# The transposition of the maxima at another place of each attention unit, and the reciprocals in four pieces

### Which function is being tuned?

```python
q_r = (x @ Wq_rope).reshape(b, s, N_HEADS, ROPE)
k_r = x @ Wk_rope
scores = (jnp.einsum('bqhd,bkhd->bhqk', q_c, k_c) + jnp.einsum('bqhd,bkd->bhqk', q_r, k_r)) / scale
attn = jax.nn.softmax(scores, axis=-1)
out = jnp.einsum('bhqk,bkhd->bqhd', attn, v_c)
```

### Which lines change?

The transposition of the maxima moves on TensorE from the head of the step to behind P.V, and it writes into the first bank of the scores instead of the bank that it shared with P.V. For that it waits for the exponentials that read this bank. P.V no longer waits for the -maximum, but the scores do. On VectorE the -maximum moves from the head of the step to behind the copy of P.V. The reciprocal of the softmax sums, one instruction over 256 columns at the end of step 7, becomes four over 64 columns each: one in step 7 ahead of the query subtractions, two in step 0 ahead of the copy of P.V, one in step 1. The division, its low half and the store move one step later each.

```diff
-        PVO, TR = AUX[:, 0:S], AUX[0:8, S:S + P]
+        PVO, TR = AUX[:, 0:S], ST[0][0:8, 0:P]
...
-        def invert_terms(dve, i):
-            dve.wait_ge(o["terms_in"], i * 16)
-            nc.vector.reciprocal(terms[:, NV, :], terms[:, NV, :]).then_inc(o["recip"], 1)
+        def invert_terms(dve, i, n):
+            if n == 0:
+                dve.wait_ge(o["terms_in"], i * 16)
+            part = terms[:, NV, TS // 4 * n:TS // 4 * (n + 1)]
+            nc.vector.reciprocal(part, part).then_inc(o["recip"], 1)
...
-            pool.wait_ge(o["recip"], i - 1)
+            pool.wait_ge(o["recip"], i * 4 - 4)
...
-            if k == 3 and from_turn(i, 2):
+            if k == 4 and from_turn(i, 2):
                 store_settled(sp, i)
...
-            if k == 1 and from_turn(i, 2):
+            if k == 2 and from_turn(i, 2):
                 divide_terms(pool, i)
-            if k == 2 and from_turn(i, 2):
+            if k == 3 and from_turn(i, 2):
                 low_terms(pool, i)
...
-            if active(i, k, 2):
-                wait_unit(pe, m["maxed"], i, k, 2, 4, 4)
-                wait_unit(pe, m["pv_out"], i, k, 6, 1, 1)
-                nc.tensor.transpose(TR, MXS[:, k % 2, :], ident[:, :]).then_inc(m["max_t"], 1)
...
                 wait_unit(pe, m["pv_out"], i, k, 6, 1, 1)
-                wait_unit(pe, m["neg_max"], i, k, 2, 1, 1)
                 for kt in range(2):
...
                 last.then_inc(m["pv"], 1)
+            if active(i, k, 2):
+                wait_unit(pe, m["maxed"], i, k, 2, 4, 4)
+                wait_unit(pe, m["exps"], i, k, 4, 2, 1)
+                nc.tensor.transpose(TR, MXS[:, k % 2, :], ident[:, :]).then_inc(m["max_t"], 1)
...
                 wait_unit(pe, m["q_low"], i, k, 3, 1, 1)
+                wait_unit(pe, m["neg_max"], i, k, 2, 1, 1)
                 for b in range(2):
...
-            if active(i, k, 2):
-                wait_unit(dve, m["max_t"], i, k, 2, 1, 1)
-                wait_dma(dve, row_in, i, k, 4, 16)
-                nc.vector.tensor_scalar(NM[:, k % 2, :], TR, -1.0, LIFT, ALU.mult, ALU.add).then_inc(m["neg_max"], 1)
...
                 reduces((0, 1))
+            if k == 0 and from_turn(i, 2):
+                for n in (1, 2):
+                    invert_terms(dve, i - 1, n)
             if active(i, k, 5):
...
                 nc.vector.tensor_copy(OSB[:, (k - 5) % G, :], PVO).then_inc(m["pv_out"], 1)
+            if active(i, k, 2):
+                wait_unit(dve, m["max_t"], i, k, 2, 1, 1)
+                wait_dma(dve, row_in, i, k, 4, 16)
+                nc.vector.tensor_scalar(NM[:, k % 2, :], TR, -1.0, LIFT, ALU.mult, ALU.add).then_inc(m["neg_max"], 1)
             if active(i, k, 1):
                 reduces((2, 3))
+            if k == 1 and from_turn(i, 2):
+                invert_terms(dve, i - 1, 3)
+            if k == 7 and from_turn(i, 1):
+                invert_terms(dve, i, 0)
             if active(i, k, 0):
...
-            if k == 7 and from_turn(i, 1):
-                invert_terms(dve, i)
...
+            for n in (1, 2, 3):
+                invert_terms(dve, TURNS, n)
             dve.sem_inc(sc["low"], NT)
```

### What did one profiled run look like?

The page is one execution under the profiler, slowest core; times in us unless marked ns, Lnnn a source line. Parts: engine busy times, 40 slices in busy tenths (PEclk is TensorE's granted clock), DMA queues, the critical chain, the costliest instruction groups (busy, mean ns, idle before and its releaser), DMA issues.

```text
span 2796.9 us, 55183 instructions
## 1 busy us (share of the span) xinstructions
PE 2699.3 (97%) x16052; PEld 2118.1 (76%) x16052; DVE 1634.1 (58%) x2805; ACT 1617.1 (58%) x1984; POOL 1577.6 (56%) x1228
## 2 busy tenths in 40 slices
PE   7999999978999999999999999999999998799999
PEld 5878888855777777777777777777777776688887
DVE  7772223166777777777777777777777773322221
ACT  3331222165777777777777777777777784121221
POOL 2441000035788888888888888878888885630000
PEclk9999999988999999999999999999999998899999
DMA  3212000044333433433333333333333335510000
GB/s 132 57 57 64 15 15 15 1 169 161 86 87 90 96 86 89 96 86 90 96 87 91 95 87 91 94 88 91 93 89 92 92 91 184 168 36 15 15 15 16
DMA packets 128841, 224.97 MB, mean 80 GB/s; under 512 B 31121, under 2 KB 57745, under 8 KB 128146
## 3 DMA queue, kind: packets, MB, share of 16 engines
q1 hardware_dynamic: 126674, 220.07, 29.9%
q10 hardware_dynamic: 2112, 4.19, 0.4%
HBM read 103.55 MB, written 52.43 MB: 56 GB/s over the span
## 4 chain that ended last, share of the span: by engine, by line
PE 68%; DVE 4%; issue 3%; ACT 2%; DMA 2%; POOL 1%; DVEq 0%; SPq 0%; ACTq 0%; POOLq 0%
PE psum L55 13%; PE psum L56 13%; PE psum L57 13%; PE psum L1228 10%; PE psum L1288 7%; PE psum L1287 7%; PE psum L1267 4%; DVE MXS L1329 1%; PE psum L1245 1%; DVE X L1345 1%; ACT X L1314 1%; DMA XTL<-att_n 0%; DVE X L1347 0%; DMA exq<-X 0%; ACT VA L918 0%
## 5 line engine op out<-in xcount | busy, mean ns | idle before, releaser
L1174 POOL TENSOR_TENSOR PL<-PB,PH 128x1024 f16<-128x1024 f32 x512 | 1086.6, 2143 | 316.5 <-ACT PH L1305 312.8
L1329 DVE TENSOR_REDUCE MXS<-psum 128x2 f32<-128x512 f32 x1024 | 654.1, 678 | 2.5 <-PE psum L1228 2.4
L1305 ACT CAST PH<-PB 128x1024 f16<-128x1024 f32 x512 | 535.8, 1047 | 46.9 <-ACT PB L1302 5.2
L1302 ACT ACTIVATE PB<-psum 128x1024 f32<-128x1024 f32 x512 | 523.0, 1022 | 10.3 <-PE psum L1288 3.9
L1288 PE MATMUL psum<-X,K 128*128 128x512 f32 x1024 | 407.8, 398 | 0.0
L55 PE MATMUL psum<-XAH,WRH 128*128 128x512 f32 x1024 | 405.2, 396 | 2.6 <-DVE VREST L795 2.3
L1287 PE MATMUL psum<-X,K 89*128 89x512 f32 x1024 | 407.1, 398 | 0.1
L56 PE MATMUL psum<-XAH,WRL 128*128 128x512 f32 x1024 | 405.6, 396 | 0.0
L57 PE MATMUL psum<-XAL,WRH 128*128 128x512 f32 x1024 | 403.1, 394 | 0.0
L1228 PE MATMUL psum<-K,X 72*128 72x256 f32 x2048 | 382.6, 307 | 6.5 <-ACT X L1315 3.6
L1228 PEld LDWEIGHTS psum<-K,X 72*128 72x128 f32 x2048 | 277.6, 189 | 104.9 <-issue 47.0
(11 more groups left out here) (135 smaller groups left out, 4311.3 us busy)
## 6 DMA issues: line engine op xcount, KB each, us to landing
X<-X SPq DMA_DIRECT2D x256, 256.0 KB, 2.9
RAW<-in_ffw SPq DMA_DIRECT2D x44, 384.0 KB, 3.1
WRAW<-in_wrope SPq DMA_DIRECT2D x64, 256.0 KB, 3.1
att<-OSB SPq DMA_DIRECT2D x512, 32.0 KB, 1.6
b_xn<-att SPq DMA_DIRECT2D x32, 512.0 KB, 5.0
exq<-X SPq DMA_DIRECT2D x16, 512.0 KB, 4.2
exk<-X SPq DMA_DIRECT2D x16, 512.0 KB, 3.6
K<-exk SPq DMA_DIRECT2D x256, 32.0 KB
```

What stands on the lines that cost most here:

```text
L1174: nc.gpsimd.tensor_tensor(PL[:, k % 2, half_at], PB[:, b, :], PH[:, k % 2, half_at], ALU.subtract).then_inc(m["p_low"], 1)
L1302: nc.scalar.activation(PB[:, b, :], ST[b], ACT.Exp, scale=SC).then_inc(m["exps"], 1)
L1305: nc.scalar.copy(PH[:, slot, 1024 * b:1024 * (b + 1)], PB[:, b, :]).then_inc(m["p_high"], 1)
L1329: nc.vector.tensor_reduce(MXS[:, (k - 1) % 2, 2 * j:2 * j + 2], MX[j % 2].rearrange("p (q n) -> p q n", q=2), AXX, ALU.max).then_inc(m["ma ...
```

### How long did it take before?

| what | value |
| --- | --- |
| time, median of 3 runs | 2799.32 us (2795.42 to 2800.71) |
| profiled execution: time | 2798.68 us |
| profiled execution: span | 2796.9 us |
| granted TensorE clock, mean | 0.984 of full speed |
| TensorE busy | 2699.3 us, 97% of the span |
| VectorE busy | 1634.1 us, 58% |
| ScalarE busy | 1617.1 us, 58% |
| GpSimd busy | 1577.6 us, 56% |

### What was predicted before the run?

TensorE was taken to set the pace in the attention stage. From 2799 us, 21 us of stalls were taken off and 5 us for the transposition's place added: 2783 us, range 2773 to 2799 us.

### Did it help?

New time over old: 0.9857, so faster.

| kernel | median | lowest to highest | ratio to before, 95% interval |
| --- | --- | --- | --- |
| before | 2799.68 us | 2795.42 to 2800.71 | |
| after | 2757.72 us | 2755.51 to 2764.02 | 0.9857, 0.9837 to 0.9876 |

The profiled execution of after took 2757.07 us, with a span of 2755.3 us.

The account below looks back on a forecast made before the run.

Parts of the forecast that it names:

- The stall behind the long reciprocal: Attention stage, once per eight units: VectorE held 1.74 us, P.V waits for the -maximum; about 0.7 us a turn, 21 us in all.
- the change removes the stall by two ways: Attention stage: P.V no longer waits for the -maximum, and short reciprocal pieces fit VectorE's idle time; 21 us won.
- the pieces, put at 0.45 to 0.5 us each, fit into VectorE's idle time: VectorE: two pieces fit the widened 0.9 us idle before the copy of P.V, one the 0.96 us before the first subtraction.
- the transposition's net cost of 0.02 us a unit, 5 us in all: TensorE behind P.V: open load and two waits cost 0.1 to 0.15 us; the old place returns 0.03 to 0.13 us.
- The strongest way to a slower end, a pause paid twice behind P.V: TensorE: each switch behind P.V paid twice, 0.15 us per unit more, 38 us against 21 won: 2816 us; slower 0.13.
- the -maximum comes in time for the scores: VectorE: the -maximum comes 2.8 us later, still over 1 us before the next scores, which now wait for it.

### Why the prediction missed, and what the change is worth

**The main cause of the 42 us.** Two separate parts of nearly equal worth add up. The reciprocals in four pieces, alone in the kernel before, gave 23.6 us (2774.11 us). The transposition's new place, alone, with the waits and the -maximum that moved with it, gave 19.2 us (2778.54 us). On top of the pieces it gave 16.4 us by the times as they stand (2774.11 less 2757.72), and 18.4 us when each kernel is taken against the kernel before on its own chip (42.0 less 23.6). The prediction saw the first and priced the second with the wrong sign.

**The stall behind the long reciprocal: right in size.** The forecast was 0.7 us a turn, 21 us in all, since VectorE is held for 1.74 us and P.V waits for the -maximum behind; the pieces alone measured 23.6 us. The unit without the stall is 6.460 us over 239 intervals, against a mean of 6.545 us before. The path was only in part the one named: 0.29 us of each stall stood ahead of P.V, and 0.42 us behind it, where the second pair of maxima products waited for the late reductions. That wait was not in the forecast.

**That the change removes the stall by two ways, P.V's freedom from the -maximum and the pieces: half right.** With P.V freed but the reciprocal whole, the long unit still took 6.87 us beside 6.36 us. The stall shrank from about 0.7 to 0.51 us, as the second pair of maxima products waits for reductions behind the reciprocal. With the pieces and the -maximum not freed, it was gone.

**That the pieces, put at 0.45 to 0.5 us each, fit into VectorE's idle time: right.** In the trace of after, a pair of them takes 0.95 us and the copy of P.V behind it still waits 0.21 us for TensorE; a single one takes 0.53 us, and 0.41 us of idle time follow.

**The failed step: the transposition's net cost of 0.02 us a unit, 5 us in all.** The forecast put 0.1 to 0.15 us on the new place, because there the transposition's load stands open, and gave 0.03 to 0.13 us back for the old place. Even the best ends of these two would have given only 0.03 us a unit, 8 us. The step that failed is the price of the new place. The traces show 0.02 us there (0.57 us from the first maxima product to the first query product before, 0.59 us from the transposition after). They show 0.12 us back at the old one (0.59 to 0.47 us), the upper end of what was allowed. The mean unit went from 6.460 to 6.379 us, 0.081 us or 21 us in 256 units, where a loss of 5 us was forecast.

**Why the new place is nearly free: an argument, not shown.** A transposition takes a slot of 0.109 us on TensorE: a second one right behind the first cost 27.9 us behind P.V and 27.8 us at the head of the step, 256 times 0.109 us, and the starts lie 0.11 us apart. Behind P.V the four maxima products took 0.57 us even without it, and behind the scores only 0.47 us. The rows show a difference. Behind the scores the first maxima load starts together with the last score product (1404.54 beside 1404.53) and the first maxima product follows 0.24 us later, no later than another score product would. Behind P.V the first maxima load starts only after a pause of 0.21 us, in which no load runs. On this reading that open load is the 0.1 us. With the transposition in that place, its slot and the maxima load run side by side (the load starts at 1407.30, the transposition at 1407.29), and the unit pays for the longer of the two, which it paid already. The forecast added the new slot to what stood open there, and the measured times add almost nothing.

The Trainium skill, "TensorE: Matmul & The Clock Gate", section "LDWEIGHTS (loading the stationary operand)", has a load take its columns divided by 1.2 in ns, whatever its rows. By it, 128 columns are estimated at 107 ns, close to the 0.10 us between 0.57 and 0.47 us. The rows of single loads are longer than the rule: 0.19 us for 128 columns and 0.08 us for 8, and only what lies between them, 0.11 us, agrees with it. The same page, section "Step-by-step: what each phase is for", says that TensorE pulls weight loads ahead of matmuls in flight. The trace agrees, with the load at 1404.54 beside the score product.

What the runs do show is the prices: one transposition behind P.V costs 0.02 us, a second one the full 0.109. Moved ahead of P.V, where the stream pauses too (0.33 us from the last query product to P.V instead of the 0.23 us between two query products) but no 128-column load follows, it cost 24.8 us (2782.51 us). With an unread extra one at the head of the step the old unit of 6.460 us came back. That last run also settles that the gain did not come from the waits that the change took off P.V, which stayed off. A rival fits the same prices: the pause behind P.V, about 0.1 us longer than the 0.11 us between its products, takes in one slot of any kind, whatever load follows, and the pause ahead of P.V does not. No run put another load behind P.V, so the two are not told apart.

**The strongest way to a slower end, a pause paid twice behind P.V: it did not come.** In the rows shown, the pause ahead of the first load behind P.V is 0.21 us with the transposition and without it. It only moved from the maxima load to the transposition's, and the maxima load behind has none. The slower end would have cost 38 us, and the place won 16 to 19 us.

**Where 4 us of the shorter unit went.** A unit that is 0.081 us shorter gives 20.3 us over the 250 intervals from the first P.V to the sixth from the end. From the first maxima product of the stage to the last P.V the kernel after is only 16 us shorter than the kernel with the pieces alone (1655.7 us, 665.01 to 2320.75, against 1671.7 us, 663.57 to 2335.26). Filling and emptying the row of steps took the rest: from the first maxima product to the first P.V 27.5 us pass instead of 25.7, and between the last six P.V groups 33.6 us instead of 31.0. A part of the second is seen in the last steps of the timeline of after, where no query products are left between the transposition and the scores that wait for its -maximum:

```profile
2292.72 0.27 PE L1271 MATMUL psum<-ident,MXS 128*8 128x128 f32 x1
...
2294.99 0.47 PE L1289 MATMUL psum<-X,K 89*128 89x512 f32 x1 [1.02 <-DVE NM L1345]
...
2295.60 0.63 PE L1289 MATMUL psum<-X,K 89*128 89x512 f32 x1
2296.03 0.63 PE L1290 MATMUL psum<-X,K 128*128 128x512 f32 x1
...
2299.09 0.27 PE L1271 MATMUL psum<-ident,MXS 128*8 128x128 f32 x1
...
2300.09 0.47 PE L1289 MATMUL psum<-X,K 89*128 89x512 f32 x1 [0.72 <-DVE NM L1345]
```

Two waits, of 1.02 and 0.72 us, stand before the scores, and behind the first some score products take 0.63 instead of 0.40 us. TensorE's granted clock is 0.50 there, the level of 1.2 GHz, from 2295.5 to 2298.5 us, after TensorE had been busy for 1.9 of the 3 us before 2295. While the steps fill, it is 0.51 from 677.5 to 681 us, where the kernel with the pieces alone has 1.00. That the -maximum comes in time for the scores, as the forecast had it, holds in the steady units only.

**What stays open.** What makes the pause of about 0.1 us in TensorE's stream ahead of and behind P.V was not tried. Nor was what lengthens every fourth unit of after. Three of four take 6.36 us, 0.10 us less than the 6.46 us of before, which is the 0.12 us won less the 0.02 us paid; the fourth takes 6.44 us, as from 1420.02 to 1426.46. In it the second query product comes 0.30 us after the first instead of 0.23 us:

```profile
1424.35 0.47 PE L55 MATMUL psum<-XAH,WRH 128*128 128x512 f32 x1
...
1424.65 0.39 PE L56 MATMUL psum<-XAH,WRL 128*128 128x512 f32 x1
```

With the transposition at the head of the step, as in the kernel with the pieces alone, all steady units take 6.46 us. The extra wait for the next weights stands at that step, but no run separates it.

### What carries over to other kernels?

Price an instruction on TensorE by its place: look whether the stream already loses time there (the same maxima products took 0.47 us behind a long product and 0.57 us behind short ones). Here a slot of 0.109 us put where 0.1 us was lost already cost 0.02 us, and not the sum of both; but ahead of P.V, where 0.1 us is lost too, it cost its full price, so the place has to be tried. When other engines wait for one that works in order, cut its longest instruction into pieces of the size of its idle gaps; 1.74 us in one piece cost 0.7 us a turn, and four pieces of 0.5 us cost TensorE nothing. When two parts of a change act on different waits, run each alone: here 23.6 and 19.2 us added up to the measured 42 us, and only the second had the wrong sign in the forecast. Look at the first and last steps of a pipeline by themselves: they took back 4 us of the 20 us that the steady units won.

### What did the runs show of the hardware that was not expected?

- A transposition of 128 x 8 f32 by a 128-column identity takes a slot of 0.109 us at a granted clock of 1.00 when it follows another one, though the maxima products behind a single one are shown only 0.03 us later (1407.29 and 1407.32). Here the starts shown for the short group of four were no measure of the slot; the distance to the next long product was.
- The same instruction cost 0.02 us a unit behind P.V, 0.081 us at the head of the step (18.2 us in all) and about 0.097 us ahead of P.V (24.8 us in all).
- In the first and last units, where TensorE had been partly idle (busy 1.9 of 3 us before 2295), its granted clock fell to 0.50 for some 3 us, and products of 512 columns came 0.43 us apart instead of 0.23 us.
- The four pieces took 2.0 us together (0.53, 0.95 and 0.53 us), against 1.74 us for the whole reciprocal: 0.1 us more for each instruction that was added.
